# Two changes of order in the first phase of an audio tower: VectorE's second masked scores and fourth gated product, TensorE's second retrieval

### What does this kernel compute?

```python
h = tokens(x)                                  # 16 x 939 frames of 128: framed, windowed, x cosine matrix
a = layernorm(h)
q, k, v = a @ q_w, a @ k_w, a @ v_w
w[t, s] = decay ** max(s - t - 1, 0) if s > t else 0
h = h + ((q @ k.T) * w) @ v @ o_w.T * out_scale
f = layernorm(h)
shared = (silu(f @ sw1) * (f @ sw3)) @ sw2
s = f @ gate_w.T                               # 8 experts
idx = top_k(s + biases, 2)
p = sigmoid(top_k(s, 2)); p = p / sum(p)
y_e = (silu(f @ w1[e]) * (f @ w3[e])) @ w2[e]
out = h + shared + sum over the two experts of p * y_e
```

### What was edited?

Two functions move on VectorE, and one pair changes places on TensorE, with the copies on ScalarE following the same order. Nothing is added or left out.

```diff
@@ ScalarE
                 if s1:
                     save_h(s1[0], 0)
-                if s4:
-                    save_xn2_t(*s4, 0)
                 if s3:
                     save_ret(s3[0], 1)
+                if s4:
+                    save_xn2_t(*s4, 0)
                 if s2:
                     save_xn_t(*s2, 1)
@@ VectorE
                 if s4:
                     hidden(s4[0], 2)
                     add_half(s4[0], 0, P_H, y_psum, y_added)
+                if s2:
+                    mask_scores(s2[0], s2[1], 1)
+                if s4:
+                    hidden(s4[0], 3)
                 if s4 and not last_batch(s4[0]):
                     first_rows(*s4)
                 if s1:
                     shift_of(s1[0])
-                if s2:
-                    mask_scores(s2[0], s2[1], 1)
-                if s4:
-                    hidden(s4[0], 3)
                 if s3:
                     norm2(*s3)
@@ TensorE
                 if s2:
                     turn(*s2, 0)
-                if s4:
-                    turn2(*s4, 0)
                 if s3:
                     retrieve(*s3, 1)
+                if s4:
+                    turn2(*s4, 0)
                 if s2:
                     turn(*s2, 1)
```

More of the change, by code:

```diff
@@ L608, in step @@
                     save_h(s1[0], 0)
+                if s3:
+                    save_ret(s3[0], 1)
                 if s4:
                     save_xn2_t(*s4, 0)
-                if s3:
-                    save_ret(s3[0], 1)
                 if s2:
@@ L1252, in step @@
                     turn(*s2, 0)
+                if s3:
+                    retrieve(*s3, 1)
                 if s4:
                     turn2(*s4, 0)
-                if s3:
-                    retrieve(*s3, 1)
                 if s2:
```

### What does the profiler show before the change?

One profiled execution on the slowest core, in us unless ns is written; L12 is line 12 of the kernel. 1 busy time (PEld: TensorE's weight loads), 2 busy tenths in 40 slices (PEclk: granted clock), 3 DMA queues, 4 the chain that ended last, 5 costly groups with the idle time before them and its releaser, 6 DMA issues. The chain is left out here.

```text
span 908.7 us, 22605 instructions
## 1 busy us (share of the span) xinstructions
PE 769.8 (85%) x6614; PEld 664.7 (73%) x6615; DVE 597.7 (66%) x2341; ACT 440.6 (48%) x711; POOL 565.7 (62%) x541
## 2 busy tenths in 40 slices
PE   4588999999999989999886708999999989999880
PEld 4477877778777887777774407999898978888770
DVE  5256888787897769877877463555554546666663
ACT  1445676566756666656643303444444434444430
POOL 2210367666676566766677773777777767776771
PEclk9789999999999999999998657999999989999995
DMA  7000012121121212411111133333333378888986
GB/s 269 23 23 23 14 55 65 57 62 37 50 63 55 57 34 55 102 37 36 34 36 37 44 94 83 107 103 105 105 107 101 104 180 209 232 226 217 230 192 148
DMA packets 104377, 86.55 MB, mean 95 GB/s; under 512 B 12790, under 2 KB 94116, under 8 KB 104055
## 3 DMA queue, kind: packets, MB, share of 16 engines
q1 hardware_dynamic: 81328, 47.53, 21.1%
q0 software_dynamic: 16192, 31.30, 11.5%
q10 hardware_dynamic: 6791, 6.98, 2.4%
HBM read 44.78 MB, written 42.32 MB: 96 GB/s over the span
## 5 line engine op out<-in xcount | busy, mean ns | idle before, releaser
L452 POOL DMA_INDIRECT routed<-rows,dst x256 | 260.1, 1016 | 138.3 <-issue 137.7
L485 POOL DMA_INDIRECT results<-state,x_in x190 | 189.5, 997 | 76.7 <-issue 52.4
L656 ACT COPY q_t<-bank 128x512 f16<-128x512 f16 x125 | 73.3, 586 | 196.4 <-PE bank L1321 191.3
L1078 PE MATMUL bank<-q_t,w_h 128*128 128x256 f16 x500 | 138.3, 277 | 0.3 <-ACT q_t L656 0.3
L1079 PE MATMUL bank<-q_t,w_h 128*128 128x256 f16 x500 | 137.9, 276 | 0.0
L1080 PE MATMUL bank<-q_t,w_l 128*128 128x256 f16 x500 | 137.8, 276 | 0.0
L473 POOL TENSOR_TENSOR rstd<-ve,half_neg 120x16 f32<-120x16 f32 x18 | 52.8, 2932 | 88.3 <-DVE ve L895 88.2
L1036 DVE TENSOR_TENSOR xn_t<-q_dec,bank 128x512 f32<-128x512 f32 x62 | 42.6, 686 | 65.5 <-ACT q_dec L663 63.9
L1036 DVE TENSOR_TENSOR q_dec<-q_t,bank 128x512 f32<-128x512 f32 x63 | 43.2, 686 | 61.8 <-ACT q_t L663 46.2
L1227 PE MATMUL bank<-sw_s,hid 128*120 128x128 f32 x512 | 63.9, 279 | 15.1 <-DVE hid L745 15.1
L1227 PEld LDWEIGHTS bank<-sw_s,hid 128*120 128x120 f32 x512 | 59.6, 186 | 17.7 <-DVE hid L745 17.2
(11 more groups left out here) (158 smaller groups left out, 1912.9 us busy)
## 6 DMA issues: line engine op xcount, KB each, us to landing
x_in<-routed SPq DMA_DIRECT2D x95, 132.0 KB, 2.3
x_in<-x_t SPq DMA_DIRECT2D x16, 480.5 KB
xn<-results SPq DMA_DIRECT2D x15, 420.0 KB
xn_dec<-results SPq DMA_DIRECT2D x14, 420.0 KB
out<-resid SPq DMA_DIRECT2D x10, 420.0 KB
routed<-rows,dst POOLq DMA_INDIRECT x256
ret_t<-routed SPq DMA_DIRECT2D x30, 132.0 KB
results<-state,x_in POOLq DMA_INDIRECT x190
```

What stands on the lines that cost most here:

```text
L452: nc.gpsimd.indirect_dma_start(routed, bass.IndirectOffsetOnAxis(dst[v][:, n:n + 1], 0), rows[v][:, k, j, :], None, bounds_check=ROWS - 1, ...
L485: nc.gpsimd.indirect_dma_start(results, bass.IndirectOffsetOnAxis(xg[v][:, j, C:C + 1].bitcast(I32), 0), y_s[v % YS][:, j, :], None, bound ...
L656: nc.scalar.copy(xg_t[v % 2], P_T[v % 2][:].bitcast(F16)[:, 0:2 * R].rearrange("p (h r) -> p h r", h=2)).then_inc(xg_t_ready, 1)
L1078: nc.tensor.matmul(to, w_high, x[:, 0, :], start=True, stop=False)
```

### How long did it take before?

| | |
|---|---|
| time, median of 3 runs | 906.75 us (905.51 to 908.32) |
| the profiled execution's own time | 910.56 us |
| its span in the profile | 908.7 us |
| mean granted clock of TensorE | 0.939 |
| TensorE busy, matmuls | 769.8 us (85%) |
| VectorE busy | 597.7 us (66%) |
| GpSimd busy | 565.7 us (62%) |
| ScalarE busy | 440.6 us (48%) |

### What happened to the run time?

Run time stayed within half a per cent, down by 0.27%.

Over 20 runs of each kernel the median went from 907.19 us to 904.53 us. The ratio is 0.9973 (95% interval 0.996 to 0.9986), which is 2.45 us less (the two medians lie 2.66 us apart). The forecast was 5.75 us.

The account below looks back on a forecast made before the run. The prediction took a ring across TensorE, VectorE and ScalarE, with no engine full, to bound first-phase steps. 1.2 - 0.8 = 0.4 us, 13 times, is 5.2 us, plus little from the low half's waits: 906.75 - 5.5 = about 901 us, range 893 to 908.

Parts of the forecast that it names:

- a ring through the gate, VectorE, the contraction and the copies back to the gate: First phase's steady steps, about 28 us each: no engine is full; this chain from one gate to the next sets their end.
- The product's wait: TensorE's wait before the second contraction for VectorE's fourth gated product: nearly all removed, about 1.2 us per step.
- The price of the swap: Second half's transposes wait some 0.8 us for ScalarE's copy of the first transposed half, which ran behind the retrieval before.
- The gate's own wait: TensorE's gate already waits 0.40 us for the second copy, so it starts only 0.4 us earlier.
- the sum, 1.2 - 0.8 = 0.4 us in each of 13 steps: First phase's net gain per step: product's wait removed less the second transposes' new wait; 13 times, 5.2 us.
- The normalisation was said to end about when it did: VectorE's normalisation behind the moved copy and shift: ends about when it did, since VectorE's total work is unchanged.
- The way named for a slower end: Later shift delays f16 halves, copies queue on ScalarE before the gate: 0.3 us lost per step, about 911 us; slower 0.15.
- ScalarE's normalisation did start 0.5 us later, as said: ScalarE's normalisation starts up to 0.6 us later because the shift comes later, with room before the transposes.

### Why was the prediction wrong in size?

The gain measured is 2.45 us, where 5.75 us was forecast. A step of the first phase runs from one batch's gate product to the next one's; the 13 steps counted here start at the first batch's, and the ninth of them, around 300 us, is the long one. With VectorE's fourth gated product ahead of its f16 copy and shift, TensorE's second contraction lost 13.5 us of waiting in 13 steps. With the retrieval ahead of the first transposes, the second transposes gained 9.6 us of waiting for ScalarE's copy, and the tokens (the next batch's first matmuls on x) waited 4.1 us more.

VectorE's move alone, with TensorE in the old order, took 898.8 us and, once more, 900.0 us (ratios 0.9915 and 0.9911). TensorE's swap alone, with VectorE in the old order, took 914.5 us (1.0095). Together they gave 904.5 and 903.4 us (0.9973 and 0.9961). So the swap costs 8.6 us by itself, but 3.5 to 5.7 us on top of VectorE's move. The two are not independent: the move alone leaves TensorE 7.0 us of waiting for the low f16 half, which VectorE makes and the transposes read, in the 13 steps (2.1 us in the kernel before), and the swap takes that away.

- **What bounds a step** was said to be a ring through the gate, VectorE, the contraction and the copies back to the gate. This held. With the first half's copy cut to half its columns, copy, wait and step each fell by 0.40 us, and the time to 897.4 us. But in the steps in which the engines' loop of two steps turns, an addition on VectorE and the tokens stand in the ring in place of the contraction.
- **The product's wait** was to go, 1.2 us a step. It went to zero in all 13 steps counted. Its size was too high: the 15.3 us behind it were waits of weight loads. The matmuls' own gaps before the second contraction were 13.5 us in 13 steps, 1.04 us each, and they were not even: some 1.18 us in a step without the loop's turn, 0.75 us in one with it, 2.29 us in the one long step. The kernel before, 140 to 520 us:

```profile
PE bank L1227 <- DVE hid L745: 13.4, 13, 2.3
```

- **The price of the swap**, 0.8 us before the second half's transposes, was right: 0.76 us. The copy of 0.96 us stands between two groups of transposes that share a PSUM bank, and the retrieval no longer runs beside it.
- **The gate's own wait** fell from 0.40 to 0.31 us.
- **The step that failed is the sum, 1.2 - 0.8 = 0.4 us in each of 13 steps.** In the steps with the loop's turn the product's wait had been 0.75 us, which the price of 0.76 us takes whole, and the sum has no term for the tokens. They are written to the bank that the second contraction wrote, and wait until VectorE has added that half to the residual. The addition stands behind the second normalisation and, in every second step, behind a gap of VectorE at the loop's turn. The normalisation was said to end about when it did; it ended 0.2 to 0.9 us earlier, at 19.4 to 19.5 us after the gate in place of 19.7 and 20.3 us. But in the steps with the gap the addition still started at 19.8 to 20.1 us (before: 19.9 to 20.0 us), though the contraction now ended at 18.8 in place of 19.7 us. So the five later steps without the turn became 0.55 to 0.63 us shorter, and the three ordinary ones with it 0.12 to 0.40 us longer.

In the 13 steps from the first gate on, the tokens waited 4.7 us in place of 0.6 us: 1.9 us in the first two steps, where VectorE splits weights ahead of the addition, 2.0 us in the long step and 0.8 us in three other steps with the turn.

The account of those 13 steps, in gaps before TensorE's groups: 13.5 us less before the contraction, 2.1 us less before the f16 halves' first transposes, 1.5 us less before the gate; 9.6 us more before their second transposes, 4.1 us more before the tokens, 1.3 us more in the last of these steps before the retrieval and the transposes of the first normalisation's output. The balance is 2.1 us less. The steps came to 368.1 us in place of 370.0 us, 1.9 us less. This profile has the long step at 31.8 us; another execution of the same kernel had it at 29.95 us and came to 366.0 us.

The tokens' wait is not a loss that a new order simply wins back. With the addition put between two halves of the normalisation, the tokens waited for nothing, but the retrieval then waited 1.6 us in every second step for VectorE's work behind the loop's turn, and the kernel took 910.6 us. From its branch at the turn VectorE needed 2.75 to 3.06 us to its next instruction, in every kernel. So TensorE, coming earlier, waits there for whatever of VectorE's work it needs first.

The way named for a slower end, f16 halves delayed by the later shift, did not come about: with the product moved alone, the low half was ready somewhat earlier in its step than before (23.0 to 23.2 us after the gate in the steps that follow each other; 23.3 to 23.7 us before), though ScalarE's normalisation did start 0.5 us later, as said.

What stays open: VectorE's move alone is 3.5 to 5.7 us faster than the whole change, but the first 14 steps without the long one sum to the same (363.1 and 363.2 us against 362.9 and 362.6 us). The ordinary steps are shorter by some 0.2 us each. The last two are longer by 2.6 to 2.7 us together: there TensorE waits 1.6 and 2.3 us for the low half, where in the whole change it waits 0.9 and 1.5 us before the retrieval, and its granted clock is half for 3.4 us behind each of the two longer waits, full in the whole change. With the long step the whole change's 14 steps come to 2.2 us more in one pair of profiles and to no more in the other. Most of the rest appeared in the second phase, which neither part touches.

The size of the copy agrees with the Trainium skill, page "ScalarE: Activation LUTs", section "Step-by-step: what each stage is for": one element per cycle and lane, 0.833 ns each. Here 480 columns less took 0.40 us less, 0.83 ns a column.

### What carries over to other kernels?

Two reorderings that look like one idea are worth timing apart, and together: one of these was worth 8 us, and the other cost 8.6 us alone and 3.5 to 5.7 us behind the first. An average wait can hide two kinds of step: 1.04 us here was 1.18 us in one and 0.75 us in the next. Before an engine is let loose earlier, list what it meets next, with the bank or buffer each item needs and the engine that frees it; the wait moves to the first that is not early too. Where two groups of transposes share one PSUM bank, whatever runs between them hides the copy (0.76 us a step here), so independent work belongs there.

### What did the runs show of the hardware?

VectorE showed gaps at the end of every second step with nothing that the profile shows to wait for. In the changed kernel they were 0.30 to 0.60 us in ordinary steps, behind all eight tiles of the normalisation, and 1.42 us in the long step; with a wait for the contraction and only four tiles ahead, 1.77 us. The trace has VectorE's sequencer at the turn of the loop of two steps, here in the changed kernel: the branch, which starts at 261.7 us, and the next instruction, at 264.5 us.

```profile
L292 DVEq COMPARE_BRANCH  x1: 63/63/63, 261.7 to 261.7; - x1
L292 DVEq FUSED_REGOPS  x1: 85/85/85, 264.5 to 264.5; - x1
```

From the branch to the next instruction VectorE took 2.75 to 3.06 us, at all four turns of each of the eight profiles; ScalarE took 0.26 to 0.30 us and GpSimd 0.15 to 0.16 us. What VectorE still has to run behind the branch, here 2.71 us up to the normalisation's end, covers most of it, and the rest is the gap. At each of these turns a packet of the instruction queue started between the two, 1.76 to 2.04 us before the next instruction; here it did at 262.71 us. In the Trainium skill, page "Runtime: NRT & Kernel Launch", section "Instruction fetch mechanics", a taken branch to instructions that are not held forces a fetch before the engine goes on. The packets agree; which engine a packet was for, the trace does not say.

In the changed kernel's long step the shift was late because GpSimd's reciprocal root was. VectorE's sequencer came to the branch only behind that wait, at 319.4 us, when the normalisation was already running. VectorE's timeline:

```profile
318.94 0.17 DVE L902 SCALAR_TENSOR_TENSOR shift<-mv,rstd 120x8 f32<-120x8 f32 x1 [0.57 <-POOL rstd L473]
319.02 2.17 DVE L911 TENSOR_SCALAR xn<-resid,mv,rstd 120x128 f32 x8
322.61 0.69 DVE L752 TENSOR_TENSOR resid<-bank,resid 120x512 f32 x1 [1.42 <-issue]
```

and TensorE's, where a pair of matmuls on the tokens that took 0.48 us at 265 us took 0.78 us:

```profile
323.35 0.78 PE L1105 MATMUL bank<-tok_ident_s,x_in 128*120 128x128 f32 x2 [1.97 <-DVE resid L752]
```

TensorE's granted clock fell to half (1.2 GHz) from 323.4 to 326.8 us, after this wait of 1.97 us. In the second execution of the same kernel it waited 1.75 us there and stayed at full clock (2.4 GHz), and the step was 1.87 us shorter. Of two executions of one kernel, only one paid for the wait twice. The length of the wait alone does not settle it: with VectorE's move alone the clock fell to half behind a wait of 1.57 us at 434 us, and with the addition earlier it stayed full behind one of 2.04 us at 472 us.
